# Moving the third attention's early key/value tiles out of the expert layers of an eight-layer decoder kernel

**Profiler page.** The page is one execution under the profiler, slowest core; times in us unless marked ns, Lnnn a source line. Parts: engine busy times, 40 slices in busy tenths (PEclk is TensorE's granted clock), DMA queues, the critical chain, the costliest instruction groups (busy, mean ns, idle before and its releaser), DMA issues.

```text
span 627.1 us, 11563 instructions; the slowest of 8 cores (620.3 to 627.1 us)
## 1 busy us (share of the span) xinstructions
PE 580.6 (93%) x4383; PEld 314.6 (50%) x4383; DVE 422.7 (67%) x713; ACT 390.1 (62%) x687; POOL 174.2 (28%) x166
## 2 busy tenths in 40 slices
PE   5987999999999999999999999759999999998897
PEld 2665544465565444444444444334555555555442
DVE  1366546051244459998998998968899998997442
ACT  4145341952453566777777777430999999999631
POOL 2000000000010004445454454451344444444200
PEclk9999896999999999999999999959999999999999
DMA  8972450009943012565654654684444444439103
GB/s 216 276 188 73 120 152 0 1 1 244 229 105 131 4 50 75 186 157 150 199 142 155 203 147 135 151 199 143 120 115 117 123 123 125 124 103 337 40 3 103
DMA packets 51337, 82.52 MB, mean 132 GB/s; under 512 B 6046, under 2 KB 38207, under 8 KB 51282
## 3 DMA queue, kind: packets, MB, share of 16 engines
q1 hardware_dynamic: 51282, 81.77, 46.3%
HBM read 62.98 MB, written 18.49 MB: 130 GB/s over the span
## 4 chain that ended last, share of the span: by engine, by line
PE 79%; DVE 11%; DMA 3%; ACT 3%; issue 3%; POOL 0%; SPq 0%; DVEq 0%; ACTq 0%; POOLq 0%
PE banks L1409 25%; PE banks L1757 12%; PE banks L1791 7%; PE banks L344 4%; PE banks L364 3%; PE banks L1055 3%; PE banks L1419 3%; PE banks L77 2%; PE banks L1802 2%; DVE x_largest L1902 2%; PE banks L625 2%; PE banks L630 2%; PE banks L893 2%; PE banks L639 2%; DVE x_r8T L1916 2%
## 5 line engine op out<-in xcount | busy, mean ns | idle before, releaser
L1409 PE MATMUL banks<-k_wkv,k_ctx 128*125 128x512 f32 x384 | 170.4, 593 | 1.3 <-ACT banks L1472 1.3
L1902 DVE TENSOR_REDUCE x_largest<-banks 112x1 f32<-112x500 f32 x192 | 122.6, 674 | 11.7 <-PE banks L1757 10.1
L1871 ACT ACTIVATE x_steps<-banks,x_bias,q_pair_scale 112x1000 uint16<-112x1000 f32 x96 | 113.8, 1185 | 24.1 <-PE banks L1757 20.1
L1757 PE MATMUL banks<-x_kS,q_qS 96*112 96x500 bf16 x384 | 111.3, 385 | 1.7 <-DVE x_largest L1902 1.3
L1409 PEld LDWEIGHTS banks<-k_wkv,k_ctx 128*125 128x125 f32 x384 | 69.5, 188 | 78.8 <-issue 78.6
L1893 POOL TENSOR_TENSOR x_v<-values,k_row 125x256 f16<-125x256 f32 x96 | 67.5, 724 | 98.7 <-PE banks L1802 97.9
L1547 POOL TENSOR_TENSOR k_k<-k_scale,k_whole 125x1536 f32<-125x1536 f32 x15 | 42.1, 2809 | 105.3 <-DVE k_whole L1592 105.3
L1791 PE MATMUL banks<-ident,x_steps 112*128 112x112 bf16 x768 | 53.3, 212 | 6.3 <-DVE x_r8T L1916 3.5
L1544 POOL TENSOR_TENSOR k_part<-k_rest,k_part 128x750 bf16<-128x750 f32 x30 | 47.3, 1577 | 40.2 <-ACT k_part L1492 35.5
L1791 PEld LDWEIGHTS banks<-ident,x_steps 112*128 112x128 bf16 x768 | 43.8, 99 | 28.4 <-issue 12.8
L1479 ACT ACTIVATE k_k<-banks 125x512 f32<-125x512 f32 x48 | 28.7, 597 | 46.1 <-PE banks L1409 46.1
(11 more groups left out here) (284 smaller groups left out, 789.7 us busy)
## 6 DMA issues: line engine op xcount, KB each, us to landing
x_kS<-k_parts SPq DMA_DIRECT2D x47, 375.0 KB, 3.7
k_parts<-k_part SPq DMA_DIRECT2D x45, 375.0 KB, 4.3
k_ctx<-in_all_ctxT SPq DMA_DIRECT2D x16, 750.0 KB, 5.6
w_in<-in_f_w_in SPq DMA_DIRECT2D x20, 384.0 KB
w_down<-in_f_w_down SPq DMA_DIRECT2D x20, 192.0 KB
w_in<-in_f_w_in SPq DMA_DIRECT2D x10, 352.0 KB
w_in<-in_f_w_in SPq DMA_DIRECT2D x6, 512.0 KB
w_down<-in_f_w_down SPq DMA_DIRECT2D x10, 176.0 KB
```

Source lines behind the costliest of these rows:

```text
L1409: last = nc.tensor.matmul(self.kv_ps[t // 2 % self.PAIR_RING][:, t % 2, :], self.ctx[s % self.CTX_RING][:, c, j * KP:(j + 1) * KP], self.w ...
L1757: return self.P.nc.tensor.matmul(bank, self.queries.qS[:, g // self.NC, :], slot[:, at:at + KC], start=True, stop=True)
L1871: nc.scalar.activation(self.steps[g % 2][:, 0:self.CHUNK].rearrange("p (k n) -> p k n", k=2), self.score_ps[g % 2], ACT.Exp, bias=self.bia ...
L1902: nc.vector.tensor_reduce(self.largest[:, p % 2, 2 * c + k:2 * c + k + 1], self.first_bank(g, k), X_AXIS, ALU.max).then_inc(self.max_done, 1)
```

**Starting point.**

| what | value |
| --- | --- |
| median of 3 runs | 629.84 us (628.18 to 630.35) |
| profiled execution | 628.89 us; span of its slowest core (core 1) 627.1 us |
| busy share of the span | PE 93%, DVE 67%, ACT 62%, POOL 28% |
| granted clock of the cores, mean | 0.975 to 0.989 |
| chain that ended last, by engine | PE 79%, DVE 11% |
| projection, L1055, 55 to 240 us | 96 records, 25.5 us busy |
| reduction of the first pass to maxima, L978 | 12, 1191 ns each |
| PE idle ahead of the first attention's output product, L671 | 3.3 us, ended by VectorE |
| PE idle ahead of the projections, ended by the ScalarE copy L1118 | 1.6 us |

**Task.**

```python
kvp = kv @ Wkv.T                      # kv: the context, 1500 x 256
k, v = jnp.split(kvp, 2, axis=-1)
k = _feature_map(k...)                # where(k > 0, k + 1, exp(k))
kv_summary = jnp.einsum('bhsd,bhse->bhde', k, v)
k_sum = k.sum(axis=-2)
attn = einsum(q, kv_summary) / (einsum(q, k_sum) + EPS)
out = attn * gate @ Wo.T
```

**Change tried.** Tile 0 is projected in the first attention while its denominators are worked out; tile 1 at the start of expert layer 0; tile 2 at the start of the second attention; tiles 3, 4 and 5 and the summaries 0 and 1 between matmuls 5 to 19 of the first pass, one piece behind every second matmul; the summaries 2 and 3 behind it; tile 6 where tile 3 was; tile 7 and the summaries 4 to 6 at the start and at the fourth step of expert layer 1. Nothing of it is left between the expert pairs. The third attention's own loop has one summary per tile, where it had two. The four `keep_busy` matmuls at the fourth step of expert layers 0, 1 and 2 are taken out.

```diff
 class Ffn:
-    BRIDGES, ROUTE_BRIDGE = ((0, 2, 0), (2, 2, 3), (10, 2, 3), (12, 3, 3)), 4
+    BRIDGES = ((0, 2, 0), (2, 2, 3), (10, 2, 3), (12, 3, 3))
-    LATE_WEIGHTS = 9
...
     def tensor(self, pe, x2=None):
         if x2:
             for w in range(2):
-                x2.project(pe, x2.EARLY_EXP * k, w)
+                x2.project(pe, x2.AHEAD_OF_FFN[k], w)
         if k == 1:
-            x2.summarise(pe, x2.EARLY_EXP - 2)
+            for n in (4, 5):
+                x2.summarise(pe, n)
...
         for i in range(self.n // 2 + self.LEAD + 1):
-            if k == 1 and self.LATE_WEIGHTS <= i < self.n // 2:
-                at = i - self.LATE_WEIGHTS
-                if at < 2 * (x2.EARLY - x2.EARLY_EXP - 1):
-                    x2.project(pe, x2.EARLY_EXP + 1 + at // 2, at % 2)
-                else:
-                    x2.summarise(pe, x2.EARLY_EXP - 1)
             if i < self.n // 2:
                 up(i)
-            if i == self.LEAD and not self.biased:
-                P.keep_busy(self.ROUTE_BRIDGE, 3)
+            if k == 1 and i == self.LEAD:
+                x2.summarise(pe, x2.EARLY_EXP - 1)
...
     def scalar(self, act, x2=None):
-            if k == 1 and i in (1, 2):
-                (x2.take_k, x2.take_v)[i - 1](act, x2.EARLY_EXP)
-            at = i - self.LATE_WEIGHTS
-            if k == 1 and at in (0, 2, 4):
-                x2.take_k(act, x2.EARLY_EXP + 1 + at // 2)
-                x2.take_v(act, x2.EARLY_EXP + 1 + at // 2)
+            if x2 and i in (1, 2):
+                (x2.take_k, x2.take_v)[i - 1](act, x2.AHEAD_OF_FFN[k])
...
         if k == 0:
-            x2.take_k(act, 0)
-            x2.take_v(act, 0)
 class Xattn0:
     def tensor(self, pe, next_layer, x2):
         next_layer.project(pe, 0)
+        for w in range(2):
+            x2.project(pe, 0, w)
         pe.wait_ge(self.taken, 1)
...
     def scalar(self, act, next_layer, x2):
         next_layer.take_projection(act, 0)
+        act.wait_ge(self.pv_done, KN)
+        x2.take_k(act, 0)
+        x2.take_v(act, 0)
 class Xattn1:
+    BETWEEN = (5, 7, 9, 11, 13, 15, 17, 19)
...
     def tensor(self, pe, x2):
         for w in range(2):
-            x2.project(pe, 1, w)
+            x2.project(pe, 2, w)
...
             nc.tensor.matmul(self.bank(u), ...).then_inc(self.first_done, 1)
-
-        pe.wait_ge(self.max_done, self.THIRDS * self.G - 3)
-        for w in range(2):
-            x2.project(pe, 2, w)
-        for n in range(2):
+            if u in self.BETWEEN:
+                n, w = divmod(self.BETWEEN.index(u), 3)
+                if w < 2:
+                    x2.project(pe, 3 + n, w)
+                else:
+                    x2.summarise(pe, n)
+
+        for n in (2, 3):
             x2.summarise(pe, n)
...
         for w in range(2):
-            x2.project(pe, 3, w)
+            x2.project(pe, 6, w)
...
     def scalar(self, act, x2):
-        x2.exponential(act, 0)
-        for n in (1, 2):
+        x2.exponential(act, 0, 2)
+        for n in range(2, 6):
             x2.take_k(act, n)
             x2.exponential(act, n)
             x2.take_v(act, n)
 class Xattn2:
-    EARLY, EARLY_EXP, RING = 8, 4, 8
+    EARLY, EARLY_EXP, RING = 8, 7, 8
+    AHEAD_OF_FFN = 1, 7
...
         for n in range(self.EARLY + 1, KN):
             for w in range(2):
                 self.project(pe, n, w)
-            for m in (2 * n - 14, 2 * n - 13):
-                self.summarise(pe, m)
+            self.summarise(pe, n - 2)
```

More of the change, by code:

```diff
@@ L608, in wait_bank, with tensor @@
             engine.wait_ge(self.next_values_taken, last - 5)
-    def tensor(self, pe, next_layer):
+    def tensor(self, pe, next_layer, x2):
         P, nc = self.P, self.P.nc
@@ L695, in gpsimd, with scalar @@
         last.then_inc(self.qblk_ready, 1)
-    def scalar(self, act, next_layer):
+    def scalar(self, act, next_layer, x2):
         P, nc = self.P, self.P.nc
@@ L962, in scalar @@
         P.clear_sums(256)
-        x2.take_k(act, 3)
-        x2.exponential(act, 3)
-        x2.take_v(act, 3)
+        x2.take_k(act, 6)
+        x2.exponential(act, 6)
+        x2.take_v(act, 6)
     def vector(self, dve):
@@ L1129, in exps @@
     def exps(self, n):
-        return n + 1 if n < self.EARLY_EXP else self.EARLY_EXP + 1 + max(0, n - self.EARLY + 1)
+        return max(1, n)
     def scalar(self, act):
@@ L2012, in _ @@
             def _(pe):
-                x0.tensor(pe, x1)
+                x0.tensor(pe, x1, x2)
                 f0.tensor(pe, x2)
@@ L2025, in _ @@
                 setup.scalar(act)
-                x0.scalar(act, x1)
+                x0.scalar(act, x1, x2)
                 f0.scalar(act, x2)
```

**Forecast.** It took TensorE to lead nearly the whole chain, with the weight stream close behind late in expert layer 1. Terms: -4.6 - 1.2 - 0.5 - 0.9 + 0.3 + 0.5 = -6.4, so 623.4 us, 8 in 10 between 620.4 and 627.6.

**Effect.** The kernel needs nearly the same time, 0.42% more.

The changed kernel is slower. Over 20 executions each its median is 632.75 us against 629.21 us; the ratio is 1.0042, with a 95% interval of 1.0022 to 1.0062. (The ratio leaves out executions in which a whole die was slowed; the medians don't.) The profiled execution took 630.53 us, its slowest core 628.7 us.

What follows compares the result with a forecast made beforehand.

Steps and rivals of the forecast that it cites:

- +0.5: Routing in three expert layers: without the bridge matmuls one to two idle microseconds, some risk of low clock, +0.5 us.
- The second attention's first pass, forecast at -0.5 us: Second attention: at full clock the moved tiles and summaries fit into VectorE's 14.4 us, at low clock not; -0.5 us.
- Expert layer 1, forecast at -4.6 + 0.3 us: Late pairs without projections are limited by the weight stream, -4.6 us; one summary more at the layer's start, +0.3 us.
- the strongest way to the other side: Clock falls in the three expert layers' gaps and stays low in the fuller first pass; small gains left, 632 us.
- +2.6: Expert layers, slower case: at low clock pairs take up to 2.96 us, 2.6 us more over seven pairs.
- +4: Second attention's first pass, slower case: the clock stays low in the fuller pass, +4 us.
- First attention, forecast -1.2 us: First attention: tile 0 fills most of TensorE's 3.3 us idle gap ahead of the low-clock output product; -1.2 us.
- Third attention, forecast -0.9: Third attention: three summaries fewer, at 0.31 us each; -0.9 us.

**Why the prediction was wrong.**

The prediction was 623.4 us, 6.4 us less; measured was 0.42% more, some 2.7 us on the slowest core. In what follows the first pass is the 24 matmuls of the second attention between which three of the moved tiles now stand, the bridges are the four `keep_busy` matmuls, whose result nobody reads, at the fourth step of expert layers 0 to 2, and a pair is two experts (in the first pass, two matmuls).

**The main cause** of the slower time is the removal of the bridges, above all in expert layer 2, the third. They had covered part of the wait for the routing. Without them TensorE idles 1.9 us there, not 0.9, and in the trace on four of eight cores its granted clock then falls to half (1.2 GHz instead of 2.4) for long enough that this layer takes about 24.6 us and not 21.5. Taken out of the kernel before, with nothing else changed, this removal made it 0.39% slower (ratio 1.0018 to 1.0061). Put back into the changed kernel, the bridges brought the ratio from 1.0042 to 0.9993. With only expert layer 2's bridge put back it was 0.9986 (0.9957 to 1.0014) on a second chip, where the changed kernel itself wasn't timed. That the kernel would be no faster even with all bridges is another matter, for which the first pass below counts most.

The Trainium skill, page "TensorE: Matmul & The Clock Gate", section "HAM oscillation — how this bites in real kernels", describes the same kind of loss, in a kernel whose short bursts wait for DMA for about 3 to 5 us each. The traces here agree on the kind, and differ on the size: waits of 0.5 to 1.6 us between pairs, and a single wait of 1.9 us, went ahead of a fall. The measurement decides.

**The step that failed and turned the sign:** "Without the bridge matmuls routing leaves one to two idle microseconds in three layers, with some risk of the low clock: +0.5". The idle was right, the price wasn't. The removal alone raised the mean core by 1.1 us (624.07 to 625.13) and the slowest by 2.3 (627.3 to 629.6); in the changed kernel, putting the bridges back gave the mean core 1.7 us and the slowest 3.0. So +0.5 was too little for an average core, and the time is the slowest of eight: a fall that costs 3.1 us on half of the cores will often strike one that is among the last anyhow.

**How the miss divides.** From -6.4 to +2.7 us are 9.1 us on the slowest core. The bridges are 2.5 of them (3.0 measured, 0.5 forecast), the first pass 3.4. The other 3.2 weren't taken apart; the traces show low clock in expert layer 1, in the rest of the second attention and in the fourth attention.

**The second attention's first pass, forecast at -0.5 us,** was +2.9 us in the median (18.4 to 21.3), and +4.7 against the two cores that had the full clock there before (16.6). This is the largest mis-sized term. The forecast took a pair of its matmuls at 0.62 us, 7.4 us for the twelve, and 6.4 us for the pieces between them; 13.8 us fit into VectorE's 14.4. Measured are 10.4 and 7.1 us, together TensorE's 17.44 of 17.44 us. A pair at 0.62 holds only for pairs that follow each other: their matmuls use 32 rows of the array each, and those of two neighbouring pairs share no rows, so they overlap. With a projection over all 128 rows or a summary over 125 on both sides a pair takes 1.04 us, and seven pairs stand so: 7 x 0.42 = 2.9 us, and the pieces cost 0.7 more than forecast. The full clock, on which the forecast had set the condition, did come (1.00 instead of 0.71). With half of the contraction in these projections left out, and the bridges back, the pass took 18.7 us, and the kernel's ratio to the kernel before was 0.9958 (0.9931 to 0.9985), on the second chip.

The Trainium skill, the same page, section "Packing small matmuls — row/col tiling", says that matmuls on different row groups run concurrently in the array. The pass agrees: three pairs in a row take 1.95 us, three single ones 3.1 us.

The fuller pass has a second price that the forecast lacks. With tile 2 moved from behind it, TensorE idles 1.48 us there, and in the traces of the changed kernel and its variants a core whose clock then falls loses 2.1 to 3.5 us: one of eight in the changed kernel, none of sixteen in the kernel before with and without its bridges. No run took this apart.

**Expert layer 1, forecast at -4.6 + 0.3 us:** about right where the clock held. On four cores the layer fell from 40.0 to between 35.7 and 36.6 us, and it is bound by the weights, as was argued; there the last pair waited 0.5 to 0.7 us for its weights. On three others, where the clock fell between the waits, it took 39.6 to 40.9 us and gave nothing; the eighth, with a short fall, took 36.7. The prediction had that possibility only in its sentence on the strongest way to the other side, with 0.06 on slower. That its 632 us lies near the measured median of 632.75 is luck: its own terms (+2.6, +4, -1.2, -0.9 and +0.3 from 629.84) add up to 634.6, and the first pass grew at the full clock, where that sentence had it at a low one. Two bridge matmuls ahead of each waiting pair kept the clock up on all eight cores in two kernels, at the price of about a microsecond.

**First attention, forecast -1.2 us:** 69.8 to 68.6, as forecast; the output product takes 1.95 us at full clock, where it took 3.34 on the slowest core. **Third attention, forecast -0.9:** 19.9 to 19.2.

**The sum then.** With the clock held the stages give -1.2 + 2.9 - 4.0 - 0.7 = -3.0 us, half of what was forecast. With the bridges back and filling in the waits as well, expert layer 1 gave 2.7 us and not 4.0; the average core gained 2.0 us and the slowest 0.2 (ratio 1.0000, 0.9973 to 1.0028), 0.9 without one long execution. That the average gain doesn't wholly reach the slowest core is measured. In that trace the fourth attention takes 383.3 to 384.6 us on the cores with clock 0.90 over 400 to 450 us and 388.7 on the one with 0.80, and a like order holds in the kernel before; why the cores lie further apart than before stays open.

**What to carry to other kernels.**

Matmuls that fill a wait can hold the clock for what comes behind it: before they go, price the low clock behind the wait, not the wait. Where the time is the slowest of eight cores, look at the spans of all cores and not at one: here the missing bridges, with a fall of 3.1 us on half of the cores of one trace, cost the slowest core 3.0 us and the mean core 1.7. And work put between small matmuls that overlap costs its own length plus the overlap that it breaks, here 0.4 us a pair.

**What the runs showed of the hardware that was not expected.**

- Idle of 1.9 us, once, with TensorE busy on both sides, came with clock 0.64 over a window of 9 us that begins in it; with idle of 0.94 us at the same place no core fell, in the traces of five kernels.
- In the fourth attention TensorE idles 3.7 to 3.9 us for GpSimd between 400 and 413 us. The clock fell behind it on all eight cores in all six kernels of the first chip, for a stretch that differs between cores.
- The fall hits some cores of an execution and not others under the same instructions: four of eight in the changed kernel's expert layer 2, seven of eight in the kernel before without bridges.
- The second chip ran the kernel before in 654 us instead of 629. Over 260 to 330 us in the fourth attention, where the first chip has clock 1.00 on every core, core 0 of the second has 0.86, as the second window of the kernel with half a projection shows. No trace of the kernel before was taken on that chip. The windows:

```profile
88.00:107.00 19.00, 17.37 (x108) 7.06 (x106) 14.44 (x14) 4.04 (x12) 2.18 (x3) 0.99 0.07 17
260.00:330.00 70.00, 70.00 (x187) 33.43 (x186) 51.96 (x46) 46.63 (x68) 31.29 (x16) 0.86 0.46 143
```
